# Cross-attention and ternary FFN on one core: the norm weight's bound shared by the query and key planes, ternary values as magnitude times sign

## What was changed

The bound of the norm weight, g, no longer goes to the key side alone. Each query is scaled by the root of g (the query norm's sum is multiplied by 1/g in place of UNIT^-2), and each key by root(g)/g. Scores then need no factor: the exponential reads `nb` itself with a scale of 1.0, and `scaled_max` is gone. The root is taken once (`gain_root`, `gain_scale`). The ternary step takes the magnitude with the copy, so that one compare is left; ScalarE writes the sign of the chunk (`ternary_sign`), and GpSimd multiplies the two. The order of calls is new on every engine, in the head, the loop and the tail; of the orders the loops are shown.

```diff
+    G_LIMIT = 2.0 ** 31
...
             def ternary(c):
                 p = c % 2
-                gp.wait_ge(t_pn, c + 1)
+                gp.wait_ge(t_big, c + 1)
+                gp.wait_ge(t_sign, c + 1)
                 if c == 0:
                     gp.wait_ge(ww_done, PAIRS)
-                gp.tensor_tensor(wpos[p][:, :, :], wpos[p][:, :, :], wneg[p][:, :, :], ALU.subtract).then_inc(t_dif, 1)
-                gp.wait_ge(t_dif, c + 1)
-                gp.tensor_tensor(wt[:, CG * c:CG * (c + 1), :], wpos[p][:, :, :],
+                gp.tensor_tensor(wbig[p][:, :, :], wbig[p][:, :, :], wsign[p][:, :, :], ALU.mult).then_inc(t_unit, 1)
+                gp.wait_ge(t_unit, c + 1)
+                gp.tensor_tensor(wt[:, CG * c:CG * (c + 1), :], wbig[p][:, :, :],
                                  gsr[p][:, :].unsqueeze(2).broadcast_to([P, CG, GROUP]), ALU.mult).then_inc(t_done, 1)
+
+            def gain_root():
+                gp.wait_ge(g_lim, 1)
+                gp.tensor_tensor(gpow[:, :], glim[:, :], mhalf[:, 0:1], ALU.pow).then_inc(g_pow, 1)
...
                 gp.wait_ge(sqq_done, n + 1)
                 if n >= 1:
                     gp.wait_ge(r_done, n)
-                gp.tensor_scalar(sse[:, 0:UT], ss[:, 0:UT], EPS * D, UNIT ** -2, ALU.add, ALU.mult).then_inc(sse_done, 1)
+                else:
+                    gp.wait_ge(q_inv, 1)
+                gp.tensor_scalar(sse[:, 0:UT], ss[:, 0:UT], EPS * D, qinv[:, 0:1], ALU.add, ALU.mult).then_inc(sse_done, 1)
...
             for i in range(HEAD, TAIL):
-                norm_p(i)
                 if i in W1_AT:
                     w1_home(W1_AT.index(i))
+                norm_p(i)
                 split_p_hi(i)
                 query_norms(i + 3)
+                if i in CTX_AT:
+                    ctx_low(CTX_AT[i])
                 key_norms(i + 3)
+                if i in LN_AT:
+                    ln_rstd(LN_AT[i][1], LN_AT[i][0])
                 if i - 1 in T_AT:
                     ternary(T_AT[i - 1])
-                if i in CTX_AT:
-                    ctx_low(CTX_AT[i])
-                if i in LN_AT:
-                    ln_rstd(LN_AT[i][1], LN_AT[i][0])
                 if i + 1 in CTX_AT:
                     ctx_scaled(CTX_AT[i + 1])
...
-            def scaled_max(n, u):
+            def exps(n, u):
                 act.wait_ge(nb_done[u], n + 1)
-                if n == 0:
-                    act.wait_ge(g_back, 1)
-                act.activation(nbs[u][:, :], nb[u][:, :], ACT.Copy, scale=gback[:, 0:1]).then_inc(nbs_done[u], 1)
-
-            def exps(n, u):
-                act.wait_ge(nbs_done[u], n + 1)
                 if n >= 1:
                     act.wait_ge(lo_done[u], n)
                 for t in range(QT):
                     last = act.activation(Pr[u][:, t, :], bS[u][:, t * SKV:(t + 1) * SKV], ACT.Exp,
-                                          bias=nbs[u][:, t:t + 1], scale=gback[:, 0:1], accum_out=su[u][:, t:t + 1])
+                                          bias=nb[u][:, t:t + 1], scale=1.0, accum_out=su[u][:, t:t + 1])
                 last.then_inc(exp_done[u], 1)
...
-                    act.wait_ge(t_pn, c - RING + 1)
+                    act.wait_ge(t_big, c - RING + 1)
                 act.activation(slot(c).rearrange(flat3),
-                               fpr[half][:, CG * k:CG * (k + 1), :].rearrange(flat3), ACT.Copy, scale=2.0).then_inc(t_wb, 1)
+                               fpr[half][:, CG * k:CG * (k + 1), :].rearrange(flat3), ACT.Abs, scale=2.0).then_inc(t_wb, 1)
+
+            def ternary_sign(c):
+                half, k = divmod(c, CHUNKS // 2)
+                act.wait_ge(s_ffn[half], 16)
+                if c >= 2:
+                    act.wait_ge(t_done, c - 1)
+                act.activation(wsign[c % 2][:, :, :].rearrange(flat3),
+                               fpr[half][:, CG * k:CG * (k + 1), :].rearrange(flat3), ACT.Sign).then_inc(t_sign, 1)
...
             for i in range(HEAD, TAIL):
+                if i in CTX_AT:
+                    ctx_copy(CTX_AT[i])
+                square_q(i + 3)
+                o_hi(i - 1, 0)
+                p_hi(i)
                 if i + 3 in T_AT:
                     ternary(T_AT[i + 3])
-                o_hi(i - 1, 0)
-                square_q(i + 3)
-                p_hi(i)
+                if i in T_AT:
+                    ternary_sign(T_AT[i])
                 square_k(i + 3)
-                scaled_max(i + 1, 0)
+                k_hi(i + 2)
                 o_hi(i - 1, 1)
-                k_hi(i + 2)
                 exps(i + 1, 0)
                 q_hi(i + 3)
-                scaled_max(i + 1, 1)
-                if i in CTX_AT:
-                    ctx_copy(CTX_AT[i])
                 exps(i + 1, 1)
                 if i + 1 in X_AT:
                     x_hi(X_AT[i + 1])
...
             for i in range(HEAD, TAIL):
+                scores(i + 1, 0)
                 attend(i - 1, 0)
-                scores(i + 1, 0)
                 keys(i + 3)
+                turn_k(i + 2)
                 scores(i + 1, 1)
                 attend(i - 1, 1)
-                turn_k(i + 2)
+                project(i - 1, 0)
                 queries(i + 4)
-                project(i - 1, 0)
                 project(i - 1, 1)
...
-                dve.tensor_reduce(gsum[:, :], w2x, AX.X, ALU.add, apply_absolute_value=True).then_inc(t_sum, 1)
+                dve.tensor_reduce(gsum[:, :], w2x, AX.X, ALU.add).then_inc(t_sum, 1)
...
-                dve.tensor_tensor(wpos[c % 2][:, :, :], w2x, scale, ALU.is_gt)
-                dve.scalar_tensor_tensor(wneg[c % 2][:, :, :], w2x, -1.0, scale, ALU.mult, ALU.is_gt).then_inc(t_pn, 1)
+                dve.tensor_tensor(wbig[c % 2][:, :, :], w2x, scale, ALU.is_gt).then_inc(t_big, 1)
...
+                dve.tensor_scalar(glim[:, :], gmax[:, :], TINY, G_LIMIT, ALU.max, ALU.min).then_inc(g_lim, 1)
+                dve.wait_ge(g_lim, 1)
+                dve.reciprocal(qinv[:, :], glim[:, :]).then_inc(q_inv, 1)
                 dve.wait_ge(g_bound, 1)
                 dve.reciprocal(ginv[:, :], gbound[:, :]).then_inc(g_inv, 1)
-                dve.tensor_scalar(gback[:, :], gbound[:, :], UNIT ** -2, None, ALU.mult).then_inc(g_back, 1)
+
+            def gain_scale():
+                dve.wait_ge(g_pow, 1)
+                dve.tensor_tensor(groot[:, :], glim[:, :], gpow[:, :], ALU.mult).then_inc(g_root, 1)
                 dve.wait_ge(g_inv, 1)
-                dve.tensor_scalar(gs[:, :], gg[:, :], ginv[:, 0:1], UNIT, ALU.mult, ALU.mult).then_inc(s_gg, 1)
+                dve.wait_ge(g_root, 1)
+                dve.scalar_tensor_tensor(gs[:, :], gg[:, :], ginv[:, 0:1], groot[:, :], ALU.mult, ALU.mult).then_inc(s_gg, 1)
...
             for i in range(HEAD, TAIL):
                 k_norm(i + 2)
                 q_lo(i + 2)
+                recip(i, 1)
+                if i in LN_AT:
+                    ln_first(*LN_AT[i])
                 if i in X_AT:
                     x_lo(X_AT[i])
+                maxes(i + 1, 0)
+                if i in LN_AT:
+                    ln_second(*LN_AT[i])
+                rescale(i)
+                if i in T_AT:
+                    t_scale(T_AT[i])
                 if i - 2 in LN_AT:
                     ln_norm(*LN_AT[i - 2])
-                recip(i, 1)
                 o_lo(i - 1, 0)
-                maxes(i + 1, 0)
-                if i in T_AT:
-                    t_scale(T_AT[i])
-                if i in LN_AT:
-                    ln_first(*LN_AT[i])
-                rescale(i)
                 p_lo(i)
+                maxes(i + 1, 1)
                 split_p_lo(i)
                 o_lo(i - 1, 1)
                 if i - 1 in T_AT:
                     t_compare(T_AT[i - 1])
-                maxes(i + 1, 1)
                 k_lo(i + 2)
-                if i in LN_AT:
-                    ln_second(*LN_AT[i])
                 recip(i + 1, 0)
                 if i % PAIRS == 0 and i >= PAIRS:
                     residual(i // PAIRS - 1)
...
```

More of the change, by code:

```diff
@@ L73, in xattn_ffn @@
         gs = sb("gs", [P, 1])
-        gback = sb("gback", [P, 1])
+        glim = sb("glim", [P, 1])
+        gpow = sb("gpow", [P, 1])
+        groot = sb("groot", [P, 1])
+        qinv = sb("qinv", [P, 1])
         ident = sb("ident", [P, P])
@@ L107, in xattn_ffn @@
         gsr = [sb(f"gsr{i}", [P, CG], bf16) for i in range(2)]
-        wpos = [sb(f"wpos{i}", [P, CG, GROUP], bf16) for i in range(2)]
-        wneg = [sb(f"wneg{i}", [P, CG, GROUP], bf16) for i in range(2)]
+        wbig = [sb(f"wbig{i}", [P, CG, GROUP], bf16) for i in range(2)]
+        wsign = [sb(f"wsign{i}", [P, CG, GROUP], bf16) for i in range(2)]
         wt = Wor[:, 0:H // 2, :].rearrange(flat3).bitcast(bf16).rearrange("p (n k) -> p n k", k=GROUP)
@@ L227, in xattn_ffn @@
         t_scr = sem("t_scr")
-        t_pn = sem("t_pn")
-        t_dif = sem("t_dif")
+        t_big = sem("t_big")
+        t_sign = sem("t_sign")
+        t_unit = sem("t_unit")
```

(319 more changed lines are left out.)

142 lines of the change are left out of this document (67 added, 75 removed).

## The program it belongs to

```python
# x (4,256,256), ctx (4,256,128); H = 16 heads of D = 128; HIDDEN = 1024, GROUP = 64
q = rmsnorm((layernorm(x) @ Wq).reshape(B, Sq, H, D), gq)
k = rmsnorm((ctx @ Wk).reshape(B, Skv, H, D), gk)
v = (ctx @ Wv).reshape(B, Skv, H, D)
scores = einsum('bqhd,bkhd->bhqk', q, k) / sqrt(D)
out = einsum('bhqk,bkhd->bqhd', softmax(scores), v)
x = x + out.reshape(B, Sq, H * D) @ Wo

def ternary(w):                     # groups of 64 along the flat weight
    wb = w.astype(bfloat16).reshape(-1, 64)
    scale = clip(mean(abs(wb), axis=-1), 1e-8)
    return clip(round(wb / scale), -1, 1) * scale

h = square(relu(layernorm(x) @ ternary(W_fc).T))
x = x + (h * rsqrt(mean(square(h)) + eps)) @ ternary(W_proj).T
```

## Where the time went without the edit

| | before |
|---|---|
| profiled execution's own time | 312.21 us |
| its span in the profile | 310.4 us |
| ScalarE (ACT) busy | 281.3 us, 91% |
| VectorE (DVE) busy | 274.9 us, 89% |
| TensorE (PE) busy | 273.8 us, 88% |
| GpSimd (POOL) busy | 222.1 us, 72% |
| chain that ended last, by engine | ACT 52%, issue 14%, PE 11%, DVE 9%, DMA 9% |
| granted TensorE clock | full in every slice |

### One profiled run, no edit

One profiled execution on the slowest core, in us unless ns is written; L12 is line 12 of the kernel. 1 busy time (PEld: TensorE's weight loads), 2 busy tenths in 40 slices (PEclk: granted clock), 3 DMA queues, 4 the chain that ended last, 5 costly groups with the idle time before them and its releaser, 6 DMA issues.

```text
span 310.4 us, 7764 instructions
## 1 busy us (share of the span) xinstructions
PE 273.8 (88%) x2185; PEld 246.4 (79%) x2185; DVE 274.9 (89%) x725; ACT 281.3 (91%) x1181; POOL 222.1 (72%) x355
## 2 busy tenths in 40 slices
PE   7798868998889988889898888799889899999994
PEld 6787667898878888788888787788888687889894
DVE  4679989999999999999989899999999889887983
ACT  2799989999999999999999999999999999984770
POOL 3757886668787876887777668888889674563662
PEclk9999999999999999999999999999999999999999
DMA  6988795955554558565555855655559654530003
GB/s 209 319 235 220 154 229 128 236 104 119 110 98 87 95 107 102 99 111 108 102 97 93 172 106 97 105 111 111 107 100 170 117 104 88 104 68 4 0 29 108
DMA packets 116075, 37.74 MB, mean 122 GB/s; under 512 B 106304, under 2 KB 115520, under 8 KB 116032
## 3 DMA queue, kind: packets, MB, share of 16 engines
q1 hardware_dynamic: 115744, 37.24, 58.5%
q10 hardware_dynamic: 288, 0.00, 0.0%
HBM read 9.96 MB, written 1.05 MB: 35 GB/s over the span
## 4 chain that ended last, share of the span: by engine, by line
ACT 52%; issue 14%; PE 11%; DVE 9%; DMA 9%; POOL 1%; SPq 1%; POOLq 0%; ACTq 0%; DVEq 0%
ACT Pr L795 14%; ACT sqj L760 8%; ACT Q L771 8%; ACT sqj L751 8%; DMA TQ<-Q 7%; ACT kh L782 4%; ACT Oh L809 4%; ACT nbs L788 3%; PE bS L1230 2%; DVE Q L1480 2%; DMA Wkr<-in_L_xattn_Wk 2%; DVE nb L1492 1%; DVE Ol L1456 1%; ACT Pq L803 1%; DVE kn L1472 1%
## 5 line engine op out<-in xcount | busy, mean ns | idle before, releaser
L795 ACT ACTIVATE Pr<-bS,nbs,gback 128x256 f32<-128x256 f32 x128 | 75.2, 627 | 1.1 <-DVE Pq L1503 0.4
L1046 PE MATMUL bO<-T,ch 128*128 128x256 f16 x128 | 35.0, 274 | 19.8 <-DMA T<-Pq 13.6
L542 POOL TENSOR_SCALAR Pq<-Pr,rs 128x256 f16<-128x256 f32 x64 | 31.2, 488 | 29.5 <-DVE rs L1499 22.3
L1492 DVE TENSOR_REDUCE nb<-bS 128x2 f32<-128x512 f32 x64 | 43.6, 682 | 0.8 <-PE bS L1048 0.8
L602 POOL TENSOR_TENSOR rr<-sse,mhalf 128x4 f32<-128x4 f32 x32 | 38.2, 1195 | 3.2 <-DVE Q L1480 0.7
L1046 PE MATMUL bS<-kh,TQ 128*128 128x256 f16 x128 | 35.2, 275 | 4.9 <-DMA TQ<-Q 3.3
L1046 PE MATMUL bY<-WWh,Oh 128*128 128x256 f32 x128 | 36.9, 289 | 0.6 <-DVE Ol L1456 0.6
L592 POOL TENSOR_TENSOR rr<-sse,mhalf 128x4 f32<-128x4 f32 x32 | 34.9, 1090 | 2.7
L533 POOL TENSOR_SCALAR Pr<-Pr,rs 128x256 f32<-128x256 f32 x64 | 31.6, 493 | 6.7 <-DVE rs L1499 1.4
L1047 PE MATMUL bY<-WWl,Oh 128*128 128x256 f32 x128 | 35.8, 279 | 0.0
L1048 PE MATMUL bY<-WWh,Ol 128*128 128x256 f32 x128 | 35.7, 279 | 0.0
(11 more groups left out here) (223 smaller groups left out, 1116.6 us busy)
## 6 DMA issues: line engine op xcount, KB each, us to landing
Wqr<-in_L_xattn_Wq SPq DMA_DIRECT2D x8, 256.0 KB, 3.4
Wor<-in_L_xattn_Wo SPq DMA_DIRECT2D x2, 1024.0 KB, 7.9
Wkr<-in_L_xattn_Wk SPq DMA_DIRECT2D x8, 128.0 KB, 3.1
Wvr<-in_L_xattn_Wv SPq DMA_DIRECT2D x2, 512.0 KB, 5.9
T<-Pq SPq DMA_TRANSPOSE x64, 3.2
WvT<-in_L_ffn_W_fc SPq DMA_DIRECT2D x1, 1024.0 KB, 6.4
Wor<-in_L_ffn_W_proj SPq DMA_DIRECT2D x1, 1024.0 KB, 6.5
out<-xn SPq DMA_DIRECT2D x4, 256.0 KB, 2.2
```

What stands on the lines that cost most here:

```text
L542: last = gp.tensor_scalar(planes(1, 0)[:, t], tiles_p(1)[:, t], rs[1][:, t:t + 1], UNIT, ALU.mult, ALU.mult)
L795: last = act.activation(Pr[u][:, t, :], bS[u][:, t * SKV:(t + 1) * SKV], ACT.Exp, bias=nbs[u][:, t:t + 1], scale=gback[:, 0:1], accum_out= ...
L1046: pe.matmul(dst, sth, mvh, start=start, stop=False, **kw)
L1492: dve.tensor_reduce(nb[u][:, :], bS[u][:, :].rearrange("p (t k) -> p t k", t=QT), AX.X, ALU.max, negate=True).then_inc(nb_done[u], 1)
```

## Measured

The edit saved 3.8% of the run time.

The kernel after took 301.52 us (300.69 to 306.67, 4 runs) against 313.68 us (311.68 to 314.33, 4 runs): a ratio of 0.9622, with an interval of 0.957 to 0.9674. The forecast was 302.5 us.

The account below looks back on a forecast made before the run. The prediction took ScalarE to bound the attention loop, VectorE close behind: net minus 18 us on ScalarE, some 15 in the loop, of which about 11 come off 313.2, giving 302.5 us, range 296 to 309.5.

Parts of the forecast that it names:

- ScalarE bounds the loop: Attention loop, about 45 to 265 us: ScalarE is the limit, busy 49.38 and 49.66 of 50 us, VectorE close behind.
- ScalarE nets minus 18 us: ScalarE: 64 scalings go, 25.2 us; 16 Signs come, 7.2 us; net minus 18 us, some 15 in the loop.
- about 11 us arrive: Attention loop: of 15 us relief about 11 come off, as VectorE still holds about 200 us; loop at 207 to 210.
- the root of the norm weight: Head: the square root of the norm weight is paid once; no size was given.
- the new orders add or take 2 or 3 us: Head: the new orders of calls may add or take 2 or 3 us.
- TensorE's wait for the turned probabilities does not shrink: TensorE's waits for turned probabilities, 12.1 us in 100, are a transfer's latency and stay.
- The rival, 32 table loads and 340 us: ScalarE: if the loaded table lacks Sign, 16 Signs bring 32 loads, 41 us; about 340 us; slower had chance 0.07.

## Afterwards

### Why the prediction was right, and which of its terms were mis-sized

**Main cause.** The change takes about 30 us of work off ScalarE, which set the pace of the attention loop: 64 tiny scalings, and one memory operand on each of 128 exponentials. It puts 5 us of Signs on. With both costs put back in the otherwise unchanged kernel after, it took 319.2 us against 302.4 on the same chip. That is 16.8 us, more than the whole measured gain of 12.2 us (313.68 to 301.52): what is left of the change without this relief (the Signs, one compare less, the root, the orders) makes a kernel slower than the one before. The change also needs its new orders to harvest it: with every order old and both parts of the change in, the kernel took 307.7 us.

**That ScalarE bounds the loop: right.** It was 49.4 to 49.7 of 50 us busy before. With the costs back it is 49.8 of 50 and TensorE does 367 matmuls in 50 us; without them 399.

**That ScalarE nets minus 18 us, 25.2 of scaling less 7.2 of Sign: too small, and composed wrongly.** The terms were durations of rows. From start to start the 64 scalings took 18.5 us, not 25.2. Nor did each exponential wait for one to come out of the pipe: 24 scalings had their exponential right behind them and took about 0.45 us, the other 40 had another instruction there and took about 0.19. Sign was priced at 447 ns; the next instruction starts 0.30 us behind it, which makes 5 us for 16. Left out altogether was the exponential's scale: as a column in memory it cost 0.09 us on each of 128 instructions, 11.5 us. With that operand alone put back, the exponential went from 0.45 to 0.55 us and the kernel to 307.2 us. The Trainium skill, ScalarE: Activation LUTs, section "What ACT_TABLE_LOAD costs", states that each pointer operand of one value per partition adds about 93 ns to an ACTIVATE; the trace agrees, with 0.09 to 0.10 us. The net is about 18.5 + 11.5 - 5 = 25 us.

**That about 11 us arrive, for VectorE stops the loop: the total held, the way there did not.** In the old orders less arrived: 3 us with the norm weight's part alone (310.2 us), 5.5 with both (307.7). Between the first and the last batch's residual these two took 174.5 and 173.5 us, against 178.6 before and 172.4 in the kernel after; most of the loop's gain was thus there in the old orders too. But their first residual came 1.7 and 0.9 us later than before, and in the kernel after 2.5 earlier. Part of that may be the root of the norm weight, which the prediction put in the head without a price: the first query norms began 2.1 us later with the norm weight's part alone, and finding the bound earlier brought the first residual from 103.8 to 102.9 us. In the loop VectorE was 48.8 of 50 us busy in that kernel, and ScalarE waited 3.5 us in 100 for the transfer that turns the queries, against 0.6 before. That VectorE is what stops the kernel after is not shown: it holds 28% of the chain that ended last, DMA 22% and TensorE 15%, and no run took work off it alone. That the total fits is in part luck, for three errors offset each other: the relief was some 7 us larger than said, less of it came out than said, and the orders gave more.

**That the new orders add or take 2 or 3 us: too little.** With both parts in, they are worth about 5 us, and by the runs most of this lies in the head: new orders in the loops alone left the time at 307.1 us. The first batch's residual starts at 99.2 us in the kernel after, at 102.6 with all orders old, and at 103.8 with new loops and the old head, where the clock was reduced for 5 us. To find the norm weight's bound early is not the reason: with that moved in the kernel with new loops and old head it took 307.0 us. Which of the head's other moves it is stays open, and so does how much of the later start is the clock's. Without ScalarE's relief the orders did not help: that kernel took 319.2 us, slower than the kernel before. It has the Signs on top, 4.9 us of the engine that is full, so what the orders alone do is not shown.

**That TensorE's wait for the turned probabilities does not shrink: wrong, with no effect on the total that a run shows.** Its idle time there fell from 12.1 to 6.9 us in 100, and the part that the transfer ended from 10.0 to 1.5. With new loops and old head and tail the transfer's part fell likewise, from 5.6 us with all orders old to 1.7, but 4.8 us of waiting for VectorE's remainders took its place, and the kernel's time did not move.

**The rival, 32 table loads and 340 us: it did not come about.** One load of 1283 ns stands in every profile, also where Abs and Sign are in the program. The Sign instructions run beside the exponentials at the price of the copy, 0.31 us from start to start.

### What to carry to other kernels

Price the instructions of a full engine from one start to the next, not by the durations of their rows, and look at their operands as well as their number: here a scale read from memory cost 11.5 us of ScalarE, against 18.5 for the 64 removed instructions. Relief of the engine that sets the pace pays only until the next one is full; put the removed costs back one at a time and together in the new kernel to see how far it reaches (about 5, 5 and 17 us here). A new order is judged with the relief in and with it out. Marks in the trace, such as each batch's last step, tell whether a gain lies in the loop or ahead of it, and the granted clock of each profile is read before two of them are compared.

### What the runs showed of the hardware that was not expected

- A scale read from memory adds 0.09 to 0.10 us to an ACTIVATE of 128x256, and to a scaling of 128x2: 0.09 us from its start to the next with an immediate, 0.19 us with a column (152.55 to 152.74 before).
- A tiny ACTIVATE costs 0.09 to 0.19 us when nothing behind it needs it, and 0.37 to 0.45 us when the next instruction reads its result. In both cases its row says 0.28 to 0.42 us.
- Rows of ScalarE grow while the pace stays: exponentials 0.45 us apart had durations of 0.52 us at 141 us and 0.82 us at 156 us of the same profile. The busy share of 96 to 97% from 100 to 200 us in the kernel after is therefore partly such stretching.
- Behind the waits of 3.8 and 4.2 us for turned queries in the two kernels with new loops and an old head, TensorE's matmuls started 0.21 us apart in place of 0.11 for some 5 us. From this pace, an estimate: 2.4 us more of TensorE. In the kernel with all orders old the same wait was 3.5 us, and the clock stayed full.
- TensorE's granted clock, full throughout the profile of the kernel before, fell in the head of the first profile of the kernel after. Its slices, and those of the second profile:

```profile
PEclk9699799999999999999999999999999999999999
```

```profile
PEclk9999999999999999999999999999999999999999
```

From 11.93 us on, matmuls of 128x256 started 0.21 us apart in the first, against 0.12 us at 9.1 us, so at the lower of the two levels (1.2 in place of 2.4 GHz); ahead of that TensorE had waited 0.64 us for a piece of the context.
